# A decoder layer on one core: decays by a scan along rows, norms applied at later evacuations, projections placed between the Gram products

### Which function is being tuned?

```python
x = x + attn(layernorm(x)); x = x + cross(layernorm(x), ctx); x = x + experts(layernorm(x))

# attn: 16 heads of 32, 100 tokens
q = l2norm(silu(conv4(silu(x @ Wq.T + bq))))       # l2norm: x / (|x| over all 512 + 1e-6)
k = l2norm(silu(conv4(silu(x @ Wk.T + bk))))
v = silu(conv4(silu(x @ Wv.T + bv)))
a, b = sigmoid(x @ Wa.T + ba), sigmoid(x @ Wb.T + bb)        # one of each per token and head
S = a * S - a * b * outer(S @ k, k) + b * outer(v, k)        # token by token
o = q @ S;  out = o @ Wo.T + bo
```

### Which lines change?

The matrix of decays is computed by one scan on VectorE along the rows of each batch: state = a * state + diag(b), where row r restarts because a of the first token is set to 0. The values of a go to DRAM (`Ad`) and are loaded back broadcast over the partitions (`AB`); GpSimd writes the diagonal of b (`DI`). The logarithm, the mask products on TensorE, the exponential and the multiplication by `MB` are gone. k is no longer normalised in place: its sums of squares are taken per token behind the transposes (`accum_out`), and the inverse norms go in as per-partition scalars where products are evacuated (k_inv2 in the couplings and in WM, the norm of k in Vt, the inverse norm of q where the output product is added to X). The layer norm runs batch by batch through VectorE, ScalarE and TensorE. The gates are projected ahead of K; four groups of V's projection stand behind K's, and the other twelve groups of V and q between the Gram products. The zero rows of the experts' buffer are written in 38 parts, 12 ahead of the couplings and 26 behind them.

```diff
+            sp.dma_start(Ad.rearrange("b h t -> h b t"), gT[0:H, :, :]).then_inc(S("ad_out"), 16)
...
+            def decay_rows(b):
+                sp.dma_start(AB[b % 2][:], Ad[b].rearrange("h t -> (h t)").partition_broadcast(T)).then_inc(S(f"ab_in{b % 2}"), 16)
+            decay_rows(0)
+            decay_rows(1)
+            zero_rows(range(Z_EARLY))
...
                 sp.wait_ge(S("e_done"), b + 1)
                 sp.dma_start(Ed[b], EB[p][:]).then_inc(S(f"ed_out{p}"), 16)
+                if b + 2 < B:
+                    decay_rows(b + 2)
                 sp.wait_ge(S("bb_done"), b + 1)
                 sp.dma_start(Bd[b], BB[p][:]).then_inc(S(f"bd_out{p}"), 16)
                 if b:
                     diagonal_blocks(b - 1)
             diagonal_blocks(B - 1)
+            sp.dma_start(Wo[:], WoT.rearrange("(k p) n -> p k n", p=P)).then_inc(S("wo_in"), 16)
+            zero_rows(range(Z_EARLY, ZPARTS))
...
# GpSimd
-                pool.tensor_tensor(LR[p][:], la[:, b, :].unsqueeze(2).broadcast_to([T, H, T]),
-                                   upto[0:T, 0:T].unsqueeze(1).broadcast_to([T, H, T]), ALU.mult).then_inc(S("lr_done"), 1)
...
+                pool.tensor_tensor(DI[b % 2][:], gtok[:, b, H:].unsqueeze(2).broadcast_to([T, H, T]),
+                                   ident[0:T, 0:T].unsqueeze(1).broadcast_to([T, H, T]), ALU.mult).then_inc(S("di_done"), 1)
...
# TensorE
-                for i in range(4):
-                    last = mm(PS[i][0:T, 0:4 * T], later[0:T, 0:T], LR[p][:, 4 * i:4 * i + 4, :], True, True)
...
+            values_and_queries(range(V_FIRST))
+            pe.wait_ge(S("post_act"), 1)
...
+                for c in range(KC):
+                    last = pe.transpose(PS[4 + b % 4][0:T, c * P:(c + 1) * P], kT[:, c, b, :], ident[:])
+                last.then_inc(S("k_pe"), 1)
+            pe.wait_ge(S("k_tok"), B)
+            done = V_FIRST
+            for b in range(B):
                 if b >= 1:
                     pe.wait_ge(S("bb_done"), b)
...
                 last.then_inc(S("g_pe"), 1)
+                upto = V_FIRST + (16 - V_FIRST) * (b + 1) // B
+                values_and_queries(range(done, upto))
+                done = upto
...
# ScalarE
+                act.activation(SQk[:], Kt[:, b, :], ACT.Square, accum_out=k_sq[:, b:b + 1]).then_inc(S("k_sqr"), 1)
+            act.wait_ge(S("k_sqr"), B)
+            act.activation(k_nrm[:], k_sq[:], ACT.Sqrt).then_inc(S("kn_act"), 1)
+            values_and_queries(range(V_FIRST, 16))
             act.wait_ge(S("dg_in"), 16 * NB * B)
...
-                act.activation(Vt[:, b, :], PS[2 + b % 2][0:T, :], ACT.Copy).then_inc(S("vt_ev"), 1)
-            norms(1, qT, SQq, PS[6:8])
+                act.activation(Vt[:, b, :], PS[2 + b % 2][0:T, :], ACT.Copy, scale=k_nrm[:, b:b + 1]).then_inc(S("vt_ev"), 1)
...
# VectorE
+            def decays(b):
+                p = b % 2
+                dve.wait_ge(S(f"ab_in{p}"), 16 * (b // 2 + 1))
+                dve.wait_ge(S("di_done"), b + 1)
+                if b >= 2:
+                    dve.wait_ge(S(f"ed_out{p}"), 16 * (b // 2))
+                dve.tensor_tensor_scan(EB[p][:].rearrange("r h t -> r (h t)"), AB[p][:], DI[p][:].rearrange("r h t -> r (h t)"), 0.0,
+                                       ALU.mult, ALU.add).then_inc(S("e_done"), 1)
...
+                if c == 1:
+                    decays(0)
+            decays(1)
...
-                tt(EB[p][:], EB[p][:], MB[p][:], ALU.mult).then_inc(S("e_done"), 1)
...
-                    tt(blocks, sums[:, :, 0:64].rearrange("r c (i s) -> r c i s", i=2),
-                       EB[p][:, g::4, 0:64].rearrange("r c (i s) -> r c i s", i=2), ALU.mult)
-                    last = tt(diag_cols(BB[p], 2)[:, g::4, :], sums[:, :, 64:T], EB[p][:, g::4, 64:T], ALU.mult)
+                    for i, s0, w in BLK:
+                        last = stt(diag_cols(BB[p], i)[:, g::4, :], sums[:, :, s0:s0 + w], k_inv2[:, b:b + 1],
+                                   EB[p][:, g::4, s0:s0 + w], ALU.mult, ALU.mult)
                 last.then_inc(S("bb_done"), 1)
+                if b + 2 < B:
+                    dve.wait_ge(S("bb_done"), b + 1)
+                    decays(b + 2)
...
-            normalise(1, qT, "qkv_done")
+            dve.wait_ge(S("qn_act"), 1)
+            own(ts(q_inv[:], q_inv[:], L2_EPS, None, ALU.add))
+            dve.reciprocal(q_inv[:], q_inv[:]).then_inc(S("qkv_done"), 1)
```

More of the change, by code:

```diff
@@ L65, in decoder_layer @@
     ROWS = (E * MAXNT + 1) * P
-    ZPARTS = 19
+    ZPARTS, Z_EARLY = 38, 12
     LOW = 100.0
@@ L73, in decoder_layer @@
     SCALE = float(D) ** -0.5
-    LEAST_DECAY = 2.0 ** -63
+    V_FIRST = 4
     with ExitStack() as stack:
@@ L115, in decoder_layer @@
         gtok = place(base, "gtok", [T, B, 32])
-        la = place(base, "la", [T, B, H])
+        k_sq = place(base, "k_sq", [T, B])
+        k_nrm = place(base, "k_nrm", [T, B])
+        k_inv = place(base, "k_inv", [T, B])
+        k_inv2 = place(base, "k_inv2", [T, B])
+        q_inv = place(base, "q_inv", [T, B])
         sd = place(base, "sd", [T, B])
@@ L162, in decoder_layer @@
         PBk = at("PBk", [P, KC, B, TP], after_b - 2 * size([T, B, D]))
[L163 to L171, removed]
+        PBv = at("PBv", [P, KC, B, TP], after_b - size([T, B, D]))
+        SQk = at("SQk", [T, D], after_b - size([T, D]))
+        PBq = at("PBq", [P, KC, B, TP], later_phases - size([T, B, XW]))
+        SQq = at("SQq", [P, KC, B, T], after_b + size([P, KC, B, T]))
+        AB = [place(cur, f"AB{p}", [T, H * T]) for p in (0, 1)]
+        DI = [place(cur, f"DI{p}", [T, H, T]) for p in (0, 1)]
         EB = [place(cur, f"EB{p}", [T, H, T]) for p in (0, 1)]
+        Wk = at("Wk", [P, KC, D], cur[0])
+        gT = at("gT", [32, B, T], cur[0] + size([P, KC, D]))
+        Wab = at("Wab", [P, KC, 32], cur[0] + size([P, KC, D]) + size([32, B, T]))
         BB = [place(cur, f"BB{p}", [T, H * T]) for p in (0, 1)]
-        ZR = place(cur, "ZR", [P, ROWS // P * XW // ZPARTS])
+        assert size([P, KC, D]) + size([32, B, T]) + size([P, KC, 32]) <= 2 * size([T, H * T])
         cur = [a_b_c]
         MI = place(cur, "MI", [P, NB, LAST, LAST])
[L178 to L181, removed]
         CW = place(cur, "CW", [P, 2, KC, TAPS, P])
+        DT = place(cur, "DT", [P, NB, LAST, LAST])
         TU = place(cur, "TU", [P, NB * CUT * 31])
         TL = place(cur, "TL", [P, NB * (31 - CUT) ** 2])
+        ZR = place(cur, "ZR", [P, ROWS // P * XW // ZPARTS])
         cur = [after_b]
@@ L263, in _, with zero_rows @@
             sp.dma_start(Wq[:], WqT.rearrange("(k p) n -> p k n", p=P)).then_inc(S("wq_in"), 16)
-            sp.dma_start(Wo[:], WoT.rearrange("(k p) n -> p k n", p=P)).then_inc(S("wo_in"), 16)
-            sp.wait_ge(S("zr_set"), 1)
-            for j in range(ZPARTS):
-                n = ROWS // ZPARTS
-                sp.dma_start(XGd[j * n:(j + 1) * n, :].rearrange("(p r) d -> p (r d)", p=P), ZR[:, :]).then_inc(S("rows_zero"), 16)
+            def zero_rows(parts):
+                n = ROWS // ZPARTS
+                for j in parts:
+                    sp.dma_start(XGd[j * n:(j + 1) * n, :].rearrange("r d -> (r d)").rearrange("(p x) -> p x", p=P), ZR[:, :]).then_inc(S("rows_zero"), 16)
+            sp.wait_ge(S("a_first"), 1)
+            sp.dma_start(Ad.rearrange("b h t -> h b t"), gT[0:H, :, :]).then_inc(S("ad_out"), 16)
+            sp.wait_ge(S("zr_set"), 1)
+            sp.wait_ge(S("ad_out"), 16)
+            def decay_rows(b):
[3 more added lines that the diff above has]
+            zero_rows(range(Z_EARLY))
             def diagonal_blocks(b):
@@ L289, in _ @@
             sp.wait_ge(S("vt_ev"), B)
+            sp.wait_ge(S("ns_pe"), 1)
             sp.wait_ge(S("md_out"), 16)
@@ L368, in _ @@
             own = Handoff(pool, S("pool_own"))
-            for t, v in ((ident, 0.0), (later, 0.0), (upto, 0.0), (before, 0.0)):
+            for t, v in ((ident, 0.0), (before, 0.0)):
                 last = pool.memset(t[:], v)
             own(last)
-            for t, sign, op in ((ident, 1, ALU.not_equal), (later, -1, ALU.is_ge), (upto, 1, ALU.is_gt), (before, 1, ALU.is_ge)):
+            for t, sign, op in ((ident, 1, ALU.not_equal), (before, 1, ALU.is_ge)):
                 pool.affine_select(out=t[:], in_=t[:], compare_op=op, fill=1.0, base=0, pattern=[[-sign, P]],
@@ L382, in _ @@
                       allow_small_or_imprecise_dtypes=True).then_inc(S("iota_e"), 1)
-            pool.wait_ge(S("la_done"), 1)
-            pool.wait_ge(S("masks"), 5)
-            pool.wait_ge(S("k_done"), 1)
-            for b in range(B):
-                p = b % 2
-                if b >= 2:
-                    pool.wait_ge(S("ld_pe"), b - 1)
-                pool.tensor_tensor(LR[p][:], la[:, b, :].unsqueeze(2).broadcast_to([T, H, T]),
-                                   upto[0:T, 0:T].unsqueeze(1).broadcast_to([T, H, T]), ALU.mult).then_inc(S("lr_done"), 1)
```

(209 more changed lines are left out.)

24 lines of the change are left out of this document (15 added, 9 removed).

### What did one profiled run look like?

One profiled execution on the slowest core, in us unless ns is written; L12 is line 12 of the kernel. 1 busy time (PEld: TensorE's weight loads), 2 busy tenths in 40 slices (PEclk: granted clock), 3 DMA queues, 4 the chain that ended last, 5 costly groups with the idle time before them and its releaser, 6 DMA issues.

```text
span 1049.1 us, 15128 instructions
## 1 busy us (share of the span) xinstructions
PE 883.7 (84%) x5708; PEld 667.2 (64%) x5708; DVE 541.6 (52%) x908; ACT 355.4 (34%) x559; POOL 245.8 (23%) x307
## 2 busy tenths in 40 slices
PE   3936778996489989999844689999999999999995
PEld 2413344554355555665424678998999899998885
DVE  4535759982423454454447775264264642228381
ACT  2342233114022323332334664153153621126261
POOL 0009925000501201122113042122122321112221
PEclk9978788998578889788966899999999999999998
DMA  8923750005744555654047887056065641008360
GB/s 309 414 82 107 208 144 1 0 29 152 241 127 130 162 167 168 206 150 145 24 139 253 285 291 257 30 159 221 30 195 178 215 161 40 30 30 264 111 218 23
DMA packets 93746, 159.95 MB, mean 152 GB/s; under 512 B 32926, under 2 KB 65694, under 8 KB 93562
## 3 DMA queue, kind: packets, MB, share of 16 engines
q1 hardware_dynamic: 86890, 144.16, 42.4%
q0 software_dynamic: 5936, 14.95, 4.5%
q10 hardware_dynamic: 864, 0.10, 0.1%
HBM read 124.97 MB, written 37.09 MB: 154 GB/s over the span
## 4 chain that ended last, share of the span: by engine, by line
PE 45%; DMA 10%; DVE 9%; ACT 4%; issue 4%; POOLq 1%; POOL 0%; ACTq 0%; DVEq 0%
PE PS L485 42%; DMA ST<-in_GU 6%; DVE GWL L1178 3%; ACT GWH L903 2%; DMA out<-YS,g_idx 2%; DMA XG<-XGd 2%; PE PS L734 1%; DVE BC L1134 1%; PE PS L668 1%; ACT TR L851 1%; DMA ST<-in_DN 1%; DVE nmax L1129 1%; DVE HTL L1183 1%; PE PS L709 1%; ACT UU L847 1%
## 5 line engine op out<-in xcount | busy, mean ns | idle before, releaser
L485 PE MATMUL PS<-GWH,XTH 128*128 128x384 f32 (+1 forms) x576 | 191.0, 332 | 8.0 <-DVE XTL L1173 5.9
L485 PE MATMUL PS<-GWH,XTL 128*128 128x384 f32 (+1 forms) x576 | 186.9, 325 | 0.0
L485 PE MATMUL PS<-GWL,XTH 128*128 128x384 f32 (+1 forms) x576 | 186.9, 324 | 0.0
L485 PEld LDWEIGHTS PS<-GWH,XTH 128*128 128x128 f32 x576 | 110.1, 191 | 11.8 <-issue 11.4
L1178 DVE TENSOR_TENSOR GWL<-ST,GWH 128x1536 fp32r<-128x1536 f32 (+1 forms) x64 | 102.1, 1623 | 19.4 <-ACT GWH L903 19.1
L485 PEld LDWEIGHTS PS<-GWL,XTH 128*128 128x128 f32 x576 | 110.1, 191 | 0.4
L485 PEld LDWEIGHTS PS<-GWH,XTL 128*128 128x128 f32 x576 | 110.0, 191 | 0.0
L1190 DVE TENSOR_TENSOR HH<-HH,PS 128x384 f32<-128x384 f32 x72 | 37.3, 519 | 126.5 <-ACT HH L910 125.0
L910 ACT ACTIVATE HH<-PS 128x384 f32<-128x384 f32 x72 | 33.3, 462 | 185.2 <-PE PS L485 178.7
L903 ACT ACTIVATE GWH<-ST 128x1536 fp32r<-128x1536 f32 (+1 forms) x64 | 86.8, 1380 | 24.6 <-DMA ST<-in_GU 24.5
L475 POOL DMA_INDIRECT out<-YS,g_idx x18 | 28.5, 1582 | 251.8 <-DVE YS L1201 251.8
(11 more groups left out here) (223 smaller groups left out, 1464.3 us busy)
## 6 DMA issues: line engine op xcount, KB each, us to landing
ST<-in_GU SPq DMA_DIRECT2D x48, 768.0 KB, 6.7
ST<-in_DN SPq DMA_DIRECT2D x24, 768.0 KB, 6.1
XGd<-ZR SPq DMA_DIRECT2D x19, 780.0 KB, 20.6
CT<-in_ctxT SPq DMA_DIRECT2D x8, 1444.0 KB, 9.5
CN<-in_ctx SPq DMA_DIRECT2D x8, 1280.0 KB
ST<-in_GU SPq DMA_DIRECT2D x16, 512.0 KB, 5.3
Ed<-EB SPq DMA_DIRECT2D x8, 625.0 KB
Bd<-BB SPq DMA_DIRECT2D x8, 625.0 KB
```

The costliest lines, as they stand in the source:

```text
L485: return pe.matmul(o, l, r, start=start, stop=stop)
```

### What were the times without the change?

| | before |
|---|---|
| median of 3 runs | 1050.36 us (1048.01 to 1052.87) |
| the profiled execution: its own time / span in the profile | 1051.0 / 1049.1 us |
| TensorE matmul busy | 883.7 us (84%) |
| VectorE busy | 541.6 us (52%) |
| ScalarE busy | 355.4 us (34%) |
| GpSimd busy | 245.8 us (23%) |
| mean granted TensorE clock, share of full | 0.903 |

### Faster or slower?

New time over old: 0.9879, so faster.

| | before | predicted | after |
|---|---|---|---|
| median | 1051.54 us (1048.01 to 1052.87, 4 runs) | 1005 (986 to 1024) | 1037.7 us (1035.8 to 1040.74, 4 runs) |
| ratio, 95% interval | | | 0.9879 (0.9848 to 0.9911) |
| profiled execution: own time / span | 1051.0 / 1049.1 us | | 1040.74 / 1039.1 us |
| VectorE / ScalarE / GpSimd busy | 541.6 / 355.4 / 245.8 us | | 539.4 / 336.0 / 211.9 us |
| mean granted TensorE clock | 0.903 | | 0.882 |

A forecast was written before the change was run, and what follows sets the result against it. The prediction took one serial chain ahead of the loop over batches to bound the kernel. Its stages put the loop's start near 225 us, 45 us earlier, with the body unchanged: 1050 - 45 = 1005 us, range 986 to 1024.

The forecast's parts named there:

- the chain to the loop's first residual: The serial path ahead of the loop over batches: the loop was to start near 225 us, 45 us earlier.
- The couplings' stage: First to last coupling block: eight evacuations at 22.8 us plus six scans at 18 to 36, ending near 115 us.
- the way to a slower kernel: Couplings' stage: scans of about 16 us, or broadcast loads holding batches as long; about 1074 us; chance of slower 0.03.
- The start of the first coupling block: After V's first four groups, the transposes and the norms: estimated at about 65 us.
- Some 7 us earlier: Start of the projections: layer norm by batch should bring it some 7 us ahead of 23.4 us.
- Behind the inversion: Inversion to loop: only the store, loads back and first block remain, estimated at 18 us where 36.3 stood.
- The gap to the inversion: From the last coupling block to the start of the block inversion: 15.6 us, to stay as before.
- the inversion (76.0): Block inversion on VectorE: to stay at 76.6 us and end near 207 us.
- from the first residual to the end: The loop over batches: its body was to keep its cost.
- V's and q's convs: Work on V and q: to be finished under the inversion, off the path to the loop.

### Why was the prediction wrong, point by point?

Right way, wrong size: 45 us were forecast and 13.8 came. In the traces the chain to the loop's first residual was to end at 225 us and ended at 259.9, 34.9 us later. Three terms of the sum failed; the others held.

**The couplings' stage, 21.8 us of the miss: the main cause.** This is the stage from the first to the last coupling block, in which VectorE computes the decays of a batch by a scan and multiplies them into the couplings as it evacuates these. The prediction took the stage to be as long as VectorE's own work, eight evacuations and six scans, 50 us. That work was about right: six scans of 3.49 us and eight evacuations of 3.24 are 46.9, and VectorE is busy for 46.5. But the stage took 71.8 us, 21 more than before, because each scan needs 625 KB of decay rows reloaded over the same queue that stores decays and couplings and gathers the diagonal blocks. The prediction named this wait only as the way to a slower kernel and gave it no term in the sum. VectorE waited 21.3 us for reloads. Issuing them ahead of the gathers changed nothing for the better (couplings end at 146.1 instead of 144.0, and the kernel takes 1042.2 us instead of 1037.7). With seven of the eight loads issued before the stage instead of three the couplings ended at 130.6 (1027.4 us). Keeping bytes and order but cutting each 100-row transfer into 96 and 4 rows ended them at 132.3 (1028.2 us), with the DMA's busy share at 0.83 instead of 0.60 and 215 GB/s instead of 177. So it is the reloaded bytes, at the rate of 100-row transfers, that ate the head start, and not the order of the queue or the scan. The cut alone gives back 11.5 of the 21.8 us; what holds the stage at 60.3 us after it is not shown.

The trace of the kernel before would have given the missing term. That stage moved 10.2 MB in 51 us, at 200 GB/s and a busy share of 0.68; five reloads of 0.64 MB within the stage make it 13.4 MB, which is 67 us at that rate, an estimate.

The Trainium skill (DMA: Bandwidth & Descriptors, "Why a DMA increments its semaphore by 16 and not by 1", under "How many engines (k)") states that a transfer of 100 partitions is spread over 10 of the 16 engines and one of 96 over 16. This trace fits it: ten of sixteen is a share of 0.63, the stage's mean is 0.60 while scans wait, and the cut alone raised it to 0.83. Which engines were busy no view here shows.

**The start of the first coupling block, 7.2 us.** "Some 7 us earlier" for the first projections was 4.9 (18.5 instead of 23.4 us), since the layer norm passes between VectorE and ScalarE once a batch and each pass costs 1.46 us. The gates, now ahead of K, took 7.8 us where they had taken 5.6 behind it, so K began at 26.3, later than before. Then the diagonals on GpSimd ran beside K's conv and slowed it (in two of its four groups three multiply-adds took 5.71 us, in the two without GpSimd 3.23), and eight sums of squares cost 0.82 us each on ScalarE. All this is read from the trace; no run takes these costs apart.

**Behind the inversion, 7.0 us.** The prediction had 18 us from the inversion's store to the first residual; it was 25.0. VectorE opens the loop with a clamp of alpha, whose load of 400 bytes stands in the queue behind the solve's loads; before, the norm of q hid that. With that one load issued earlier the distance was 17.2 us and the kernel took 1032.0: the 18 were right but for this wait.

**What held.** The gap to the inversion (14.9 us) and the inversion (76.0) were as before, and from the first residual to the end both kernels take 779.2 us. V's and q's convs did move under the inversion: they end at 196.6 us, where q's had ended at 239.6, 6 us behind the inversion.

**Where the measured gain comes from.** The inversion ends 1.3 us later than before; all that the traces show is won behind it, 36.4 us down to 25.0. Folding the norm of q into the addition to X, done alone in the kernel before, brings 8.2 us of the 13.8; within the noise of both numbers (5.4 to 10.0 and 9.4 to 16.0) that it is over half is likely. That the rest is V and q being finished earlier is argued from the traces only: with the norm folded in alone, TensorE ends q's sums of squares at 259.1 us, 25 us behind the inversion; in the changed kernel it ends them at 216.5, ahead of the inversion's end.

### What carries over to other kernels?

When a change replaces computing by reloading, add the reload to the bytes that the stage already moves, and divide by the rate that such transfers reach in the trace: it can be the stage's limit while the DMA's busy share reads 0.6. When a share stays near 0.6 while engines wait, look at the transfers' shape: here 100 rows cut into 96 and 4 were worth 9.5 us, and another order nothing. And once a long wait is taken away, look at what had landed in its shadow, such as a load of 400 bytes at the end of a queue.

### What did the runs show of the hardware?

A scan over 1600 elements takes VectorE 3.49 us, 2.2 ns an element, in every one of its eight instances, where an undisturbed multiply of that shape took 1.82 in the kernel before. The Trainium skill (DVE: opcode table, instruction layouts, handler registers and perf-mode slots, "Datapath and trigger behaviour") says that the scan runs at half throughput; the trace agrees, with 1.9 times the multiply's time.

The 16 products of the gates, first after the transposes, took 7.8 us: the first seven stand 0.67 us apart, the rest 0.33. In the kernel before, the first five products of K, which then came first after the transposes, stood 0.67 apart as well, so a part of the gates' extra time had been K's. Later in the changed kernel, from 97.5 to 101.5 us, products of this width stand 0.67 us apart at a granted clock of 0.50 (the lower level, 1.2 GHz), and from 102 us at 1.00 they are twice as fast. But for the first products after the transposes the profile gives 1.00 in both kernels, so its rows don't explain them; this stays open.
